# A layer with decayed attention and a ternary FFN on eight cores: projections in sixths, ternary weights on VectorE, weight sums in the value stage

## The edit

- A projection group is cut in sixths of four matmuls, put in seven units of which the last is left for the drain; the eight groups of the next pair take units 0 to 55 of 64, and norms, bound and `values` loads stand in units 56 to 63. The split of the next `wqk` moves from unit 1 to unit 56 of the pair before.
- Casts to `ph` are on ScalarE for off-diagonal units with u % 3 != 0 (before u % 2 == 0), about 32 of a pair's 64 units instead of 24.
- The ternary step is two VectorE passes (`is_lt`, then `is_gt` fused with the subtraction) in units 4 to 496, where it was three GpSimd passes in units 258 to 496. GpSimd only stores the result.
- The sums of absolute weights stand in the value stage, on ScalarE, 8 or 9 pieces in each tile from tile 1 on, loaded through a ring of four.
- Squares for the bound move from GpSimd to ScalarE. `spread_sums` writes to the bank of its own query block instead of bank 7.
- Each chunk of the V weights has a place of its own, and VectorE takes half of its low parts. The first attention rows for the output projection are loaded in the last pair, 24 units before its end, in a place of their own (`ao0`).

```diff
 def cast_on_scalar(u):
 
-    return diagonal(u) is None and u % 2 == 0
+    return diagonal(u) is None and u % 3 != 0
...
-def sum_unit(i):
-
-    return 4 + 15 * i // 8
-
-
-def tern_unit(i):
-
-    return U // 2 + 2 + 15 * i // 8
-
-
-SUM_AT = {sum_unit(i): i for i in range(2 * NPC)}
-TERN_AT = {tern_unit(i): i for i in range(2 * NPC)}
+TERN_AT = {4 + 31 * i // 8: i for i in range(2 * NPC)}
 
 
 def group_at(u):
 
-    p, qb, s = u // 64, u // KC % QB, u % KC
-    if p + 1 == NP or qb == 3:
+    p, w = u // 64, u % 64
+    if p + 1 == NP or w >= 56 or w % 7 == 6:
         return None
-    for n, s0 in enumerate((5, 9, 13)):
-        g = qb * 3 + n
-        if s0 <= s < s0 + 3 and g < 8:
-            return (p + 1) * 8 + g, s - s0
-    return None
-
-
-DRAIN_AT = {u + 1: group_at(u)[0] for u in range(U) if group_at(u) and group_at(u)[1] == 2}
-
-GROUPS = [8]
-for _u in range(U + KC):
-    GROUPS.append(GROUPS[-1] + (_u + 1 in DRAIN_AT))
+    return (p + 1) * 8 + w // 7, w % 7
+
+
+DRAIN_AT = {u + 1: group_at(u)[0] for u in range(U) if group_at(u) and group_at(u)[1] == 5}
 
...
         def v_weight(dc):
-            if dc >= 2:
-                sy.wait_ge(s_wvl, dc - 1)
-            sy.dma_start(out=ring(vst, dc, 2, D), in_=wv_in[:, dc * D:(dc + 1) * D]).then_inc(s_dvst[dc % 2], 16)
+            sy.dma_start(out=stage(dc), in_=wv_in[:, dc * D:(dc + 1) * D]).then_inc(s_dvst[dc], 16)
...
+        def tern_piece(i):
+            if i >= 3:
+                sy.wait_ge(s_wtn, i - 2)
+            sy.dma_start(out=ring(wstg, i, 3, WP), in_=piece(i, wup_in, wdn_in)).then_inc(s_dw[i % 3], 16)
+
+        def attention_rows(qb):
+            sy.wait_ge(s_das[qb % 2], 32 * ((4 * (NP - 1) + qb) // 2 + 1))
+            for hl in range(2):
+                sy.dma_start(out=aov[qb % 2][:, hl, :], in_=at_scr[qb, hl].rearrange("p n q -> p (n q)")).then_inc(s_dao[qb % 2], 16)
 
...
-        v_weight(0)
-        v_weight(1)
+        for dc in range(4):
+            v_weight(dc)
         x_tile(1)
+        for dc in range(4, DC):
+            v_weight(dc)
+        x_tile(2)
...
-        x_tile(2)
-        for dc in range(2, DC):
-            v_weight(dc)
...
-        for t in range(3, NT):
-            x_tile(t)
-            if t == 8:
+        x_tile(3)
+        for t in range(1, NT):
+            if t + 3 < NT:
+                x_tile(t + 3)
+            for i in range(*sum_range(t)):
+                sum_piece(i)
...
         for u in range(U):
-            p, qb, s = u // 64, u // KC % QB, u % KC
+            p, w = u // 64, u % 64
             if u == 0:
                 qk_weights(1)
-            if qb == 0 and s == 2 and p + 1 < NP:
+            if w == 2 and p >= 1 and p + 1 < NP:
+                decay_rows(p + 1)
+            if w == 4 and p + 2 < NP:
+                qk_weights(p + 2)
+            if w == 60 and p + 1 < NP:
                 values(p + 1)
...
+            if u == U - 24:
+                sy.wait_ge(s_wol, DC)
+                attention_rows(0)
         sy.wait_ge(s_pv, U)
-        sy.wait_ge(s_wol, DC)
-        for qb in range(QB):
+        for qb in range(1, QB):
...
+        def project(g, b, sixth=None):
 
             n, j = g % 8 // 4, g % 4
             chunks = [(dc, m) for dc in range(DC) for m in range(3)]
-            if third is not None:
-                chunks = chunks[third * 8:third * 8 + 8]
+            if sixth is not None:
+                chunks = chunks[sixth * 4:sixth * 4 + 4]
             for dc, m in chunks:
...
         def spread_sums(qi):
 
             te.wait_ge(s_rl, qi + 1)
-            te.wait_ge(s_gl, GROUPS[KC * (qi + 1) + 3])
-            if qi > 0:
-                te.wait_ge(s_at, qi)
+            te.wait_ge(s_oc, qi + 1)
+            b = 4 + qi % 2
             for n in range(2):
-                i = te.matmul(ps[0:128, 3584 + n * 256:3584 + (n + 1) * 256], sel[:, n * 128:(n + 1) * 128], rl[:, 0:256],
+                i = te.matmul(ps[0:128, b * 512 + n * 256:b * 512 + (n + 1) * 256], sel[:, n * 128:(n + 1) * 128], rl[:, 0:256],
                               start=True, stop=True)
             i.then_inc(s_sel2, 1)
...
         norm_spread(0)
+        te.wait_ge(s_wto, 1)
+        te.wait_ge(s_ng, 1)
+        te.matmul(ps[0:128, 4032:4034], ones_f, wtot[:, 0:2], start=True, stop=True).then_inc(s_wtm, 1)
         te.wait_ge(s_vad, 2 * NT)
...
             if u < U and group_at(u):
-                g, third = group_at(u)
-                if third == 0:
+                g, sixth = group_at(u)
+                if sixth == 0:
                     te.wait_ge(s_gl, g)
                     te.wait_ge(s_ng, g // 8)
-                    if u >= KC:
-                        te.wait_ge(s_at, u // KC)
+                    te.wait_ge(s_thr, 2)
                     te.wait_ge(s_wqk, 4 * (g // 8) + (2 if g % 8 < 4 else 4))
-                project(g, 7, third)
-            if u < U and qb == 3 and p + 1 < NP:
-                if s == 6:
-                    te.wait_ge(s_at, u // KC)
+                project(g, 7, sixth)
+            if u < U and p + 1 < NP:
+                if u % 64 == 57:
                     te.wait_ge(s_gl, 8 * (p + 2))
                     norms(p + 1)
-                if s == 8:
+                if u % 64 == 59:
                     norm_rows(p + 1)
-                if s == 11:
+                if u % 64 == 61:
                     norm_spread(p + 1)
...
 
+        def sum_piece(i):
+            sc.wait_ge(s_dws4[i % 4], 16 * (i // 4 + 1))
+            if i > 0:
+                sc.wait_ge(s_wab, i)
+            sc.activation(wabs, ring(wsg, i, 4, WP), AF.Abs, accum_out=wsum[:, i:i + 1]).then_inc(s_wab, 1)
...
             if t > 0:
+                pieces = range(*sum_range(t))
+                for i in pieces[:4]:
+                    sum_piece(i)
                 value_high(2 * t - 2)
                 value_high(2 * t - 1)
+                for i in pieces[4:]:
+                    sum_piece(i)
         sc.wait_ge(s_dz, 96)
         for g in range(8):
             group_high(g)
+            group_square(g)
...
         stats(1)
+        for dc in range(0, DC, 2):
+            ve.wait_ge(s_wvh, dc + 1)
+            ve.tensor_sub(wv_lo[:, dc * D:(dc + 1) * D], stage(dc), wv_hi[:, dc * D:(dc + 1) * D]).then_inc(s_wvd, 1)
...
         for u in range(U + 6):
             p, qb, s = u // 64, u // KC % QB, u % KC
+            if u in TERN_AT:
+                i = TERN_AT[u]
+                ve.wait_ge(s_dw[i % 3], 16 * (i // 3 + 1))
+                if i > 0:
+                    ve.wait_ge(s_wtn, i)
+                ve.tensor_single_scalar(wneg, ring(wstg, i, 3, WP), thr[:, 2 + i // NPC:3 + i // NPC], ALU.is_lt).then_inc(s_wng, 1)
...
+            if u in TERN_AT:
+
+                ve.wait_ge(s_wng, i + 1)
+                if i >= 2:
+                    ve.wait_ge(s_dwto[i % 2], 16 * (i // 2))
+                ve.scalar_tensor_tensor(ring(wtout, i, 2, WP), ring(wstg, i, 3, WP), thr[:, i // NPC:i // NPC + 1], wneg,
+                                        ALU.is_gt, ALU.subtract).then_inc(s_wtn, 1)
             if u > KC:
...
-                    ve.tensor_mul(att, bank(7), att).then_inc(s_at, 1)
+                    ve.tensor_mul(att, bank(4 + qi % 2), att).then_inc(s_at, 1)
...
+            if u < U and p + 1 < NP:
+                if u % 64 == 57:
                     norm_max(p + 1)
-                if s == 8:
+                if u % 64 == 59:
                     norm_product(p + 1)
-                if s == 11:
+                if u % 64 == 61:
                     bound(p + 1)
...
-        for g in range(8):
-            square(g)
...
-            if u in DRAIN_AT:
-                square(DRAIN_AT[u])
+            if u == 0:
+                split_qk(1)
+            if u < U and u % 64 == 56 and p + 2 < NP:
+                split_qk(p + 2)
...
             if u in TERN_AT:
                 i = TERN_AT[u]
-                j, col = i + 2 * NPC, i // NPC
-                gp.wait_ge(s_thr, 2)
-                gp.wait_ge(s_dw[j % 3], 16 * (j // 3 + 1))
-                if i > 0:
-                    gp.wait_ge(s_wtn, i)
-                w = ring(wstg, j, 3, WP)
-                gp.tensor_single_scalar(wneg, w, thr[:, 2 + col:3 + col], ALU.is_lt).then_inc(s_wng, 1)
-                gp.tensor_single_scalar(wpos, w, thr[:, col:col + 1], ALU.is_gt).then_inc(s_wng, 1)
-                gp.wait_ge(s_wng, 2 * i + 2)
-                if i >= 2:
-                    gp.wait_ge(s_dwto[i % 2], 16 * (i // 2))
-                gp.tensor_sub(ring(wtout, i, 2, WP), wpos, wneg).then_inc(s_wtn, 1)
                 gp.wait_ge(s_wtn, i + 1)
                 gp.dma_start(out=piece(i, wup_t_scr, wdn_t_scr), in_=ring(wtout, i, 2, WP)).then_inc(s_dwto[i % 2], 16)
```

More of the change, by code:

```diff
@@ L164, in build_program @@
     qk1, at = fixed("qk1", [128, 4 * T], BF16, at)
-    wst, at_k = fixed("wst", [128, 2 * DC * 128], F32, at)
-    sq, _ = fixed("sq", [128, 2 * T], BF16, at)
+    at_s = at
```

(102 more changed lines are left out.)

60 lines of the change are left out of this document (23 added, 37 removed).

## What the kernel has to compute

```python
# per core: x [T=2048, D=1024]; 16 heads of 64; DFF = 4096
xn = layernorm(x)
q, k, v = split(xn @ qkv_w.T + qkv_b)                    # per head h
logits = q @ k.T / 8 - softplus(decay_alpha[h]) * abs(pos_k - pos_q)
s = concat_heads(softmax(logits) @ v) @ out_w.T + out_b
def ternary_linear(y, w):
    a = mean(abs(w))
    w_t = sign(w) * (abs(w) > 0.5 * a)                   # -1, 0, +1
    return (y / (rms(y) + 1e-8)) @ w_t.T
h = gelu(ternary_linear(xn, w_up))
out = x + s * silu(ternary_linear(h, w_down))
```

## Baseline

| what (slowest core of the profiled execution) | us |
|---|---|
| its own time | 3168.69 |
| span in the profile | 3166.8 |
| PE busy | 2754.8 (87%) |
| DVE (VectorE) busy | 1642.0 (52%) |
| ACT (ScalarE) busy | 1287.7 (41%) |
| POOL (GpSimd) busy | 1117.9 (35%) |
| output projection and FFN, 2104 to 3166 | 1062, PE busy 1055 |
| 192 projection matmuls in one run (chain of waits, at 237.87) | 41.44 |
| DVE subtraction to `pl`, mean in 240 to 1400 | 1.302 |
| DVE cast to `ph`, mean in 240 to 1400 | 0.780 |
| POOL `wneg`, `wpos`, `wtout`, mean in 240 to 1400 | 2.061, 2.012, 1.370 |

### One profiled run, no edit

One profiled execution on the slowest core, in us unless ns is written; L12 is line 12 of the kernel. 1 busy time (PEld: TensorE's weight loads), 2 busy tenths in 40 slices (PEclk: granted clock), 3 DMA queues, 4 the chain that ended last, 5 costly groups with the idle time before them and its releaser, 6 DMA issues.

```text
span 3166.7 us, 53424 instructions; the slowest of 8 cores (3144.8 to 3166.8 us)
## 1 busy us (share of the span) xinstructions
PE 2754.8 (87%) x19258; PEld 1115.2 (35%) x19258; DVE 1642.0 (52%) x1903; ACT 1287.7 (41%) x1714; POOL 1117.9 (35%) x845
## 2 busy tenths in 40 slices
PE   4988998998988989848948887549999999999999
PEld 2443333333333333313313332214444444444444
DVE  4663566576575676836746789600152351341441
ACT  3222566565575645524524465301251240340430
POOL 3442001110111069888888889961000000000000
PEclk9999999999999999979979999769999999999999
DMA  4342112111121121221121112233133323324233
GB/s 127 82 70 69 41 48 82 48 64 62 48 85 44 39 67 54 68 81 54 54 86 62 54 63 79 69 115 127 59 108 93 110 94 123 97 91 150 71 110 100
DMA packets 99730, 249.18 MB, mean 79 GB/s; under 512 B 16672, under 2 KB 16816, under 8 KB 93328
## 3 DMA queue, kind: packets, MB, share of 16 engines
q1 hardware_dynamic: 82064, 195.41, 19.8%
q0 software_dynamic: 17408, 50.35, 4.8%
HBM read 194.97 MB, written 50.73 MB: 78 GB/s over the span
## 4 chain that ended last, share of the span: by engine, by line
PE 54%; POOL 25%; issue 10%; DVE 5%; ACT 4%; DMA 2%; POOLq 0%; DVEq 0%; SPq 0%; ACTq 0%
POOL wneg L1145 8%; POOL wpos L1146 8%; PE ps L634 7%; PE ps L648 7%; PE ps L635 7%; PE ps L647 7%; PE ps L469 7%; POOL wtout L1150 5%; PE ps L499 4%; PE ps L529 3%; ACT pf L757 2%; PE ps L619 2%; PE ps L620 2%; PE ps L621 2%; PE ps L455 1%
## 5 line engine op out<-in xcount | busy, mean ns | idle before, releaser
L973 DVE TENSOR_TENSOR pl<-pf,ph 128x1024 bf16<-128x1024 f32 x512 | 702.4, 1375 | 426.9 <-ACT ph L769 391.7
L757 ACT ACTIVATE pf<-ps,negc 128x1024 f32<-128x1024 f32 x512 | 568.8, 1112 | 761.8 <-PE ps L510 727.3
L469 PE MATMUL ps<-xn_hi,wqk 128*128 128x512 bf16 x1024 | 331.7, 398 | 142.4 <-POOL wqk L1077 72.0
L499 PE MATMUL ps<-qk 64*128 64x512 bf16 x3072 | 430.3, 387 | 12.0 <-ACT pf L757 11.9
L529 PE MATMUL ps<-ph,vp 128*64 128x512 bf16 x2048 | 324.8, 396 | 109.6 <-DVE pl L973 94.7
L634 PE MATMUL ps<-xn_hi,wt_up 128*128 128x512 bf16 x1024 | 388.1, 379 | 1.2 <-ACT so L799 1.2
L647 PE MATMUL ps<-h_hi,wt_dn 128*128 128x512 bf16 x1024 | 388.1, 379 | 0.0
L648 PE MATMUL ps<-h_lo,wt_dn 128*128 128x512 bf16 x1024 | 388.1, 379 | 0.0
L635 PE MATMUL ps<-xn_lo,wt_up 128*128 128x512 bf16 x1024 | 388.1, 379 | 0.0
L971 DVE CAST ph<-pf 128x1024 bf16<-128x1024 f32 x320 | 278.4, 870 | 95.8 <-ACT pf L757 71.7
L1172 POOL DMA_DIRECT2D out_hbm<-gbuf x32 | 17.3, 540 | 874.0 <-DVE gbuf L1061 874.0
(11 more groups left out here) (143 smaller groups left out, 3573.7 us busy)
## 6 DMA issues: line engine op xcount, KB each, us to landing
wstg<-wup_in SPq DMA_DIRECT2D x128, 256.0 KB, 2.6
wstg<-wdn_in SPq DMA_DIRECT2D x128, 256.0 KB, 2.6
wt_up<-wup_t_scr SPq DMA_DIRECT2D x128, 256.0 KB, 2.9
wt_dn<-wdn_t_scr SPq DMA_DIRECT2D x32, 1024.0 KB, 5.7
xt<-xt_in SPq DMA_DIRECT2D x16, 512.0 KB, 3.8
vp<-v_scr SPq DMA_DIRECT2D x8, 1024.0 KB, 5.8
wup_t_scr<-wtout POOLq DMA_DIRECT2D x64, 128.0 KB, 2.5
wdn_t_scr<-wtout POOLq DMA_DIRECT2D x64, 128.0 KB, 2.6
```

Of the source, the lines that this page charges most:

```text
L469: i = te.matmul(bank(b), w, x, start=(dc, m) == (0, 0), stop=(dc, m) == (DC - 1, 2))
L499: te.matmul(bank(b + hh), part(p, kn, r, k0, k0 + 128), part(p, qn, r, q0, q0 + 512), start=n == 0, stop=False)
L757: sc.activation(ring(pf, u, 3, 1024), bank(2 * (u % 2), 2), AF.Exp, bias=negc[:, p % 2:p % 2 + 1], scale=0.125).then_inc(s_ex, 1)
L973: ve.tensor_sub(ring(pl, u, 3, 1024), ring(pf, u, 3, 1024), ring(ph, u, 3, 1024)).then_inc(s_pl, 1)
```

## Forecast, written ahead of the run

The prediction took TensorE, unevenly filled, to pace the attention stage: 3185 - 286 (attention stage) - 53 (wait for ao) + 15 (value stage) + 20 (hiccups) gives about 2880 us, range 2800 to 2985.

## Measured

The edit saved 4.1% of the run time.

The changed kernel takes 3056.11 us (median of 3 executions) against 3184.88: ratio 0.9593, 95% interval 0.9552 to 0.9634. It is faster by 129 us, where 305 were forecast. In some executions of a kernel the cores of one die or of both run at a lower clock and take longer, and the comparisons leave such executions out (of the drains-first kernel, whose profiled execution was of this kind on cores 0 to 3, core 4 is shown).

What follows compares the result with a forecast made beforehand.

Steps and rivals of the forecast that it cites:

- these waits: Attention stage: 72 us for POOL's wqk split and 70 us for the drain between groups, contained in its saving.
- its 53 us for the gap: Before the output projection: the 53.3 us wait for ao nearly goes.
- the attention stage at 184 us a pair: Attention stage: 48 units with four projection matmuls at about 3.0 us and 16 at 2.5 make 184 us.
- the forecast 1455: Attention stage: seven pairs of 184 us and a last of about 165 make 1455 us, against 1741.
- 20 us left apart for hiccups at pair ends: Attention stage: some 20 us added to the forecast time for hiccups at pair ends.
- the forecast's own prices: Attention units: 3.90 us with a third of a group, about 3.0 with four projection matmuls, 2.5 without projection.
- 20 to 30 us longer, less 10 for an earlier start: Value stage: 20 to 30 us longer from weight-sum passes and loads; the earlier start gives back about 10.
- The busy sum: Value stage: 128 pieces at 0.62 + 0.19 us add 104 us to an ACT busy for 47 of 162; fits barely.
- the 200 that the forecast added: Value stage: loads of 33.5 MB for the weight sums add some 200 GB/s to 74.
- VectorE kept up, as forecast: Attention stage: subtraction, casts, ternary passes and small work make roughly 155 us of a 184 us pair; keeps up, closely.
- the way to 3200 us: Rival: VectorE paces every unit at 3.5 us and value-stage loads add 100 us, giving 3200; slower overall had 0.01.

Runs made afterwards that it cites:

- the drains-first kernel: Changed kernel with each projection group's drain put ahead of its unit's exponential (ScalarE) and subtraction (VectorE), against the changed kernel: 2945.39 us, ratio 0.9244 to the kernel before.

## Looking back

### Why the prediction was right in direction and wrong in size

The kernel became faster as forecast, by 129 us instead of 305: 3056.11 us, where 2800 to 2985 had been given as the range.

**What brought the time.** The main cause of the measured gain is that GpSimd no longer does the ternary quantization. In the kernel before, GpSimd was busy for about 90% of the second half of the attention stage; its queue held the split of the Q and K weights behind that work (two waits of TensorE, 36 us each, in pairs 5 and 6) and the last stores of attention rows (a wait of 53 us before the output projection). Moving the ternary step alone to VectorE, with everything else as before, brought the kernel to 3070.28 us beside 3176.88: 107 of the 129 us. The full change brought head pairs 5 and 6 from 253 and 258 us to 213 and 200, and the gap in front of the output projection from 69 to 12 us (17 with the ternary step alone moved, so the early load of attention rows has about 5 of it). The forecast had these waits, and its 53 us for the gap was nearly exact (57).

**The step that failed: the attention stage at 184 us a pair.** The forecast spread the projection matmuls of the next head pair over 48 units at about 3.0 us each, with 16 more at 2.5. The unit of 3.0 us was right: undisturbed units with four projection matmuls come every 3.04 us (median). The pair was not: it took 209 us on average, as much as pairs 0 to 4 before, and the stage went down by 112 us instead of 286. The sum counted the wait between groups as gone, because a group now has a unit without projection behind it. It never asked in which order ScalarE and VectorE reach the drain in that unit, that is, the two instructions that empty the PSUM bank of a finished group. ScalarE does its one behind the unit's exponential and cast, VectorE behind its subtraction, so TensorE stood at the next group 49 times, 91 us in all, more than the 70 before. With nothing but the drain put ahead of these in its unit, the wait vanished, a pair took 186 to 201 us, and the kernel 2945.39 us (ratio 0.9244 against 0.9593): 111 us of the missing 176. The rest of this term is about 50 us, between the 1504 us that the stage then took and the forecast 1455, with 20 us left apart for hiccups at pair ends. Units with four matmuls then last 3.12 us on average instead of 3.0, and the other 16 last 2.60 instead of 2.5; TensorE waits 54 us in all for the low part of the exponentials. No run took these waits away, so that they are the cause of the rest isn't shown.

**Spreading by itself.** With three units of eight matmuls put back in the changed kernel, it took 3062.58 us (ratio 0.9643), which is not told apart from the change. With the drains first, thirds took 2971.79 us (a single execution) and sixths 2945.39. So spreading has a value, some 5 us in a pair, only once the drain is out of the way. Pairs 0 to 4 took 209 us each before, and 184 was forecast; of these 25, the forecast's own prices give spreading only 8 or 9 (194 us for a pair in thirds, 185 in sixths), 10 are the wait between groups, and for the rest it named nothing.

**The value stage, mis-sized.** The forecast was 20 to 30 us longer, less 10 for an earlier start. It became 57 us longer by the slowest cores, 51 by the medians of the eight. The busy sum was right (ScalarE has time for the passes), but ScalarE stands in a loop from tile to tile, and 8 or 9 passes of 0.82 us were put between a tile's square root and the next tile's casts, and a tile went from 12.4 to 16.7 us. Taking the loads away gave back 11 to 19 us by the medians, making the passes short 6 to 14: with either one left ScalarE is still held, for 84 us of passes in the one case, and for 40 us of passes and 77 us of waiting for loads in the other. No run took both away, and the same code varies by up to 29 us from core to core, so that the passes and loads in this loop make the whole growth is argued and not shown. Of the 194 GB/s that the stretch shows, the summed pieces are about 139 (101 of 0.262 MB from 100 to 290 us), less than the 200 that the forecast added. Whether the DMA queues or the four places of the ring held them back is open.

**VectorE kept up, as forecast.** It was busy for 1149 us of the stage, 144 in a pair (forecast 155), with 0.50 and 0.75 us for the two ternary passes (forecast 1.3 together). With the drains first it did the same work (1146 us) in a stage 122 us shorter, so it didn't set the pace of every unit, which was the way to 3200 us.

### What to carry to other kernels

- A free slot behind a piece of work doesn't hide its drain; what counts is where the drain stands in the in-order queues of the engines that do it. Put the instruction that frees a shared bank ahead of the slot's regular work, and read the boundary in the timeline before counting the wait as gone.
- Add up the old arrangement by the same unit prices as the new one. Here that gives 194 against 185 us a pair, so a forecast of 25 us less needs another source than the new arrangement.
- Before giving an idle engine more work, look whether it stands in a loop from one tile to the next. Its busy share (here 29% of the stretch) says nothing about that; what stands between its last release and its next one does.
- An engine at full load that also issues small stores and splits holds the others up at a few points only. Three waits of TensorE, 125 us in all, were found in the list of waits, and moving its ternary work away gave back 107.

### What the runs showed of the hardware

GpSimd work lengthens VectorE's instructions. In the kernel before, from 300 to 1130 us the cast to `ph` took 719 ns and the subtraction 1280; from 1180 to 2035 us, with GpSimd busy throughout (groups of DVE, busy, mean ns, idle before):

```profile
L973 DVE TENSOR_TENSOR pl<-pf,ph 128x1024 bf16<-128x1024 f32 x239 | 346.6, 1455 | 212.4 <-ACT ph L769 196.2 <-DVE ph L971 0.9
L971 DVE CAST ph<-pf 128x1024 bf16<-128x1024 f32 x149 | 150.0, 1007 | 35.3 <-ACT pf L757 24.4 <-DVE pf L964 9.0 <-PE ps L535 1.7
```

With the ternary step alone moved to VectorE, the same stretch (1180 to 1988 us) shows the two back at about their old length, so it is GpSimd's work that lengthened them:

```profile
L981 DVE TENSOR_TENSOR pl<-pf,ph 128x1024 bf16<-128x1024 f32 x243 | 307.9, 1267 | 116.2 <-ACT ph L769 100.4
L979 DVE CAST ph<-pf 128x1024 bf16<-128x1024 f32 x150 | 111.7, 745 | 27.0 <-ACT pf L757 17.0 <-DVE pf L972 9.4 <-PE ps L535 0.5
```

In the changed kernel they are at 741 and 1278 ns on average, but one cast beside GpSimd's split of wqk took 2.62 us:

```profile
758.12 2.13 POOL L1119 TENSOR_TENSOR wqk<-wst,wqk 128x1024 bf16<-128x1024 f32 x1
758.18 2.62 DVE L1011 CAST ph<-pf 128x1024 bf16<-128x1024 f32 x1
```

The cast ended at 760.80, 0.55 us after the GpSimd instruction. The Trainium skill, page "SBUF — State Buffer", section "SBUF: two separate sides", says that the two engines share a pair of ports: for some VectorE instructions (those in a 2-port mode, or with two inputs in SBUF beside a GpSimd instruction that reads SBUF) whichever of the two starts first has the pair for its whole instruction, and the other blocks. The row agrees roughly: 2.07 us were left of GpSimd's instruction when the cast began, and with a cast of 0.7 that would be 2.8, against 2.62.

In the value stage the granted clock of die 0 had a third value, between its two levels (1.2 and 2.4 GHz, 0.5 and 1.0 in the records): cores 0 and 1 show 0.81 from 138 to 300 us, cores 2 and 3 from 98 to 257 us, whenever they don't show 0.5, and matmuls of 512 columns then started every 263 ns instead of 216. Cores 4 to 7, on the other die, had 1.0 and 216 ns. The same stretch from 200 to 250 us, with its mean clock behind POOL's busy time, on core 0 and then on core 4:

```profile
200.00:250.00 50.00, 42.17 (x183) 19.44 (x184) 25.37 (x45) 29.41 (x69) 16.07 (x16) 0.73 0.68 217
```

```profile
200.00:250.00 50.00, 39.22 (x201) 19.60 (x205) 25.57 (x48) 27.28 (x65) 17.27 (x16) 0.86 0.65 205
```

The Trainium skill, page "TensorE: Matmul & The Clock Gate", section "Seeing it yourself", names a third state of 13/16 that takes a whole die. The trace agrees: 0.81 is that ratio, and all four cores of die 0 show it and none of die 1. It cost little here: the median first exponential came at 348.2 us on die 0 and at 343.3 on die 1, against 296.6 before. So about 47 us of the value stage's growth are there without this clock.
